# A fused cross-attention and mixture-of-experts layer: the second normalisation and the row scale of the feed-forward spread over other engines

## Chip, cores and metric

The kernel runs on one core of a Trainium2 chip. The metric is the time of one execution in device microseconds (us), as the median of several runs. The engines are called by their names in the profile: PE (TensorE, matrix products), DVE (VectorE), ACT (ScalarE), POOL (GpSimd) and SP (SyncE, which here only issues DMAs). Each engine works through its own instructions in the order in which they stand, and the engines wait for each other by semaphores.

## The reference

A block of 2048 tokens with 256 channels goes through cross-attention against 512 keys (16 heads of 16 channels, operands rounded to 8-bit steps) and then through a feed-forward of 8 experts, of which the router picks one for each token. What the change touches is the second normalisation and the two row scales of the feed-forward:

```python
def _layernorm(x, axis=-1, eps=1e-05):
    m = jnp.mean(x, axis=axis, keepdims=True)
    v = jnp.var(x, axis=axis, keepdims=True)
    return (x - m) / jnp.sqrt(v + eps)
...
    def _act_quant(x):
        s = 127.0 / jnp.clip(jnp.max(jnp.abs(x), axis=-1, keepdims=True), EPS, None)
        return jnp.clip(jnp.round(x * s), -128.0, 127.0) / s
...
    logits = jnp.einsum('bsh,eh->bse', x, router_w)
    idx = jnp.argmax(logits, axis=-1).reshape(-1)
    for e in range(E):
        g = bitlinear(xf, wg[e])
        u = bitlinear(xf, wu[e])
        y = bitlinear(jnp.square(jax.nn.relu(g)) * u, wd[e])
        out = out + jnp.where((idx == e)[:, None], y, 0.0)
...
x = x + _L0_xattn_ref(_layernorm(x, axis=-1), ctx_2048, ...)
x = x + _L0_ffn_ref(_layernorm(x, axis=-1), L0_ffn_router_w, ...)
```

`bitlinear` rounds its input with `_act_quant`, row by row, and its weight to three values.

## The kernel before

The 2048 tokens are 16 tiles of 128 rows. The work of one tile is spread over five turns of a loop: `tile_work(t)` of each engine does the attention of tile `t`, the queries of `t+1` (`ahead`) and the first normalisation of `t+2`, the end of the attention and the second normalisation of `t-1` (`back1`), the gate and up products of `t-2` (`ffn1`) and the down product of `t-3` and `t-4` (`ffn2`, `ffn3`). A turn has eight steps `u`, one for each pair of heads. The order on every engine is written out by hand, and is the same for each tile: four tiles stand alone at either end and eight run in a loop of two turns; after the sixteenth the rest of the last tiles is written out.

One pair of heads goes round all engines. PE writes its scores (L1343) into one of two PSUM banks; DVE takes the row maximum (`maxima`, L861, `s_max`); POOL makes the negative bias of the exponential out of it with two small instructions (`bias`, L669 `nb0` and L673 `nb`); ACT does the two exponentials (`exps`, L547), which also frees the bank for the pair after the next; SP's DMA transposes the result, and PE multiplies it with the values (L1361). In step `u` DVE takes the maximum of pair `u+2`, POOL makes its bias, and ACT does the exponentials of pair `u+1`; pairs 8 and 9 are pairs 0 and 1 of the next tile. All else stands between these instructions.

Second normalisation, for `back1`: DVE adds the residual (L1051, `x2`), takes statistics and aggregates mean and variance (L1056, L1061, `mv2`) in step 4; POOL adds epsilon and takes the power of minus one half (`second_rstd`, L637 and L639, `rstd2`), ahead of `nb0` of pair 7; DVE in step 5 subtracts the mean and multiplies with `rstd2` (`second_norm`, L1066, `ln2`), and in step 6 takes the absolute maximum, the step and its inverse (L1072, L1078, L1083). PE transposes `ln2` (`turn_second_norm`), ACT copies it out (`second_norm_out`, `lnT2`), PE makes the router's logits (`route`), and DVE finds the expert and its mask in step 7 (L1088 to L1104). POOL rounds `ln2` to integers (`input_rounded`, L645 `a_m` and L650 `a_q`), which SP transposes.

Feed-forward row scale: in step 7 DVE multiplies out the hidden values of `ffn1` (`hidden`, L1131, `h`) and takes their absolute maximum (`hidden_max`, L1136), then scales it (`hidden_abs`, L1143, `h_abs`). In step 0 of the next turn, behind the maximum of pair 2, it takes the inverse (`hidden_inverse`, L1148, `h_inv`), makes the row's factor (`hidden_factor`, L1152, `h_mul`), picks the expert's scales (`expert_steps`, `expert_select`, `sel`), multiplies the second half of the masked hidden values of `ffn3` (`by_expert`, L1123, `hm`) and takes the next tile's statistics (L815). POOL in step 0, behind the bias of pair 2, rounds `h` with the factor (`hidden_rounded`, L645 `h_m` and L650 `h_q`); SP's transpose of `h_q` is needed by DVE in step 5 (`hm`, first half).

`after(engine, signal, tile)` is a wait; `carry` is an increment of a semaphore.

## Time and profile before

| what | us |
|---|---|
| median of 3 runs | 391.53 |
| lowest and highest run | 388.87, 392.12 |
| the profiled execution | 392.16 |
| its span, first to last instruction | 390.3 |
| DVE busy in the span | 336.5 |
| PE busy | 320.5 |
| ACT busy | 283.8 |
| POOL busy | 176.1 |

The time of the profiled execution is 1.9 us more than its span, which lies around the span. All rows below are of that one execution, with times from the start of the span. A busy PE is not PE at its peak, since matrix products are pipelined. A DVE or POOL instruction may start a little before the one ahead of it ends. A wait for several semaphores is put down to the one that came last.

### The profile page before, as it was taken

What the parts mean: (1) busy time and instruction counts of PE and PEld (TensorE: products, weight loads), DVE (VectorE), ACT (ScalarE), POOL (GpSimd) and SP (SyncE); (2) the same over time, 40 slices, a digit from 0 to 9 for tenths busy, and PEclk for the clock granted to TensorE, in tenths of its full rate; (3) what the DMA queues carried; (4) which work ended last, traced back from release to release, by engine and by line L of the source; (5) the groups of instructions that cost most, each with busy time, mean ns of one, the idle gap of its engine ahead of it and who ended that gap; (6) DMA issues with size and microseconds to landing.
All of it is one profiled execution on the core that took longest, in us unless ns stands there. A gap on an engine that the chain in (4) does not pass through costs nothing.

```text
span 390.3 us, 8942 instructions
## 1 busy us (share of the span) xinstructions
PE 320.5 (82%) x2434; PEld 174.8 (45%) x2450; DVE 336.5 (86%) x752; ACT 283.8 (73%) x678; POOL 176.1 (45%) x521
## 2 busy tenths in 40 slices
PE   1956798979798889898969889999889888895964
PEld 1542334434445353545445445455445444443632
DVE  5797999999989898989968899899999998985652
ACT  1598698979777787878858778787978888783210
POOL 7322368764444443444434444444454543444211
PEclk9965555559799998989997898999999998988898
DMA  8963566556867767676876666666688677775010
GB/s 252 387 263 71 115 126 102 107 98 135 123 127 106 147 113 153 116 149 116 150 111 125 121 131 122 140 125 137 124 154 132 142 119 140 126 133 87 22 29 27
DMA packets 155752, 50.77 MB, mean 130 GB/s; under 512 B 146429, under 2 KB 153085, under 8 KB 155710
## 3 DMA queue, kind: packets, MB, share of 16 engines
q1 hardware_dynamic: 152990, 43.22, 59.0%
q10 hardware_dynamic: 2720, 7.08, 4.9%
q8 instruction: 15, 0.25, 0.3%
q14 instruction: 27, 0.22, 0.2%
HBM read 12.33 MB, written 2.10 MB: 37 GB/s over the span
## 4 chain that ended last, share of the span: by engine, by line
DVE 32%; PE 19%; ACT 19%; issue 18%; POOL 5%; DMA 2%; ACTq 2%; DVEq 1%; POOLq 0%; SPq 0%
DVE s_max L861 15%; ACT probs L547 12%; PE scores L1343 5%; PE ffn L1421 3%; PE back L1304 3%; POOL nb L673 3%; PE ffn L1463 2%; ACT w_scratch L497 2%; POOL nb L669 2%; ACT maskT L502 2%; DMA wkv_sb<-in_wkv 2%; ACTq L488 1%; PE front L1317 1%; DVE h L1131 1%; ACT qT L502 1%
## 5 line engine op out<-in xcount | busy, mean ns | idle before, releaser
L547 ACT ACTIVATE probs<-scores,nb,q_scale 128x512 uint8<-128x512 f32 x256 | 197.1, 780 | 61.1 <-POOL nb L673 60.4
L861 DVE TENSOR_REDUCE s_max<-scores 128x2 f32<-128x1024 f32 x128 | 154.8, 1210 | 21.3 <-PE scores L1343 16.7
L1343 PE MATMUL scores<-kT,qT 48*128 48x512 bf16 x256 | 91.5, 442 | 26.4 <-ACT probs L547 21.7
L669 POOL TENSOR_TENSOR nb<-s_max,q_nscale 128x2 f32<-128x2 f32 x128 | 32.8, 257 | 145.1 <-DVE s_max L861 138.5
L1343 PEld LDWEIGHTS scores<-kT,qT 48*128 48x128 bf16 x256 | 20.4, 95 | 90.9 <-ACT probs L547 70.3
L1421 PE MATMUL ffn<-gu_w,am 128*128 128x512 bf16 x210 | 58.2, 400 | 2.4 <-issue 1.3
L1361 PEld LDWEIGHTS heads_out<-V,probsT 128*128 128x128 f16 x1024 | 37.7, 99 | 34.0 <-issue 25.9
L547 ACT ACTIVATION_READ_ACCUMULATOR probs<-scores,nb,q_scale 128x1 f32 x256 | 51.4, 201 | 0.0
L1361 PE MATMUL heads_out<-V,probsT 128*128 128x16 f16 x1024 | 46.5, 172 | 2.7 <-DMA probsT<-probs 2.7
L673 POOL TENSOR_TENSOR nb<-nb,ln_levels 128x2 f32<-128x2 f32 x128 | 38.4, 300 | 10.0
L1463 PE MATMUL ffn<-dn_w,hm 128*128 128x256 bf16 x256 | 38.2, 301 | 5.7 <-DVE hm L1123 5.7
L1463 PEld LDWEIGHTS ffn<-dn_w,hm 128*128 128x128 bf16 x256 | 26.2, 107 | 13.5 <-issue 4.7
L1421 PEld LDWEIGHTS ffn<-gu_w,am 128*128 128x128 bf16 x224 | 20.3, 103 | 22.9 <-issue 8.2
L1123 DVE TENSOR_TENSOR hm<-maskT,hT 128x1024 bf16<-128x1024 bf16 x32 | 22.0, 694 | 4.9 <-issue 3.1
L1123 DVE TENSOR_TENSOR am<-maskT,aT 128x1024 bf16<-128x1024 bf16 x32 | 22.1, 692 | 3.3 <-ACT maskT L502 3.3
L1317 PE MATMUL front<-wq_sb,lnT 128*128 128x256 f32 x64 | 23.9, 468 | 0.0
L1304 PE MATMUL back<-wp_sb,attnT 128*128 128x256 f32 x64 | 22.7, 492 | 0.0
L639 POOL TENSOR_TENSOR rstd<-var,minus_half 128x1 f32<-128x1 f32 x32 | 17.8, 557 | 2.5
L502 ACT ACTIVATE qT<-front 128x1024 bf16<-128x1024 bf16 x16 | 16.3, 1020 | 2.0 <-PE front L1327 1.9
L735 POOL TENSOR_SCALAR w_raw<-w_raw,w_inv 128x512 f32<-128x512 f32 x24 | 17.6, 744 | 0.0
L1304 PEld LDWEIGHTS back<-wp_sb,attnT 128*128 128x128 f32 x64 | 13.9, 240 | 1.7
L1304 PE MATMUL back<-rT,lnT 128*128 128x8 f32 x64 | 10.1, 266 | 5.5 <-ACT lnT L502 5.4
(165 smaller groups left out, 482.8 us busy)
## 6 DMA issues: line engine op xcount, KB each, us to landing
w_raw<-in_w_experts ACTq DMA_DIRECT2D x8, 768.0 KB, 10.0
x_ln<-in_x SPq DMA_DIRECT2D x16, 128.0 KB, 2.4
x_res<-in_x SPq DMA_DIRECT2D x16, 128.0 KB, 2.4
probsT<-probs SPq DMA_TRANSPOSE x128, 3.1
out_x<-y SPq DMA_DIRECT2D x16, 128.0 KB, 1.9
ctxT<-in_ctx_t ACTq DMA_DIRECT2D x1, 512.0 KB, 4.6
wkv_sb<-in_wkv SPq DMA_DIRECT2D x1, 512.0 KB, 6.2
bias_row<-in_biases SPq DMA_DIRECT2D x1, 260.0 KB
```

The lines of the kernel that those rows point to most:

```text
L502: nc.scalar.activation(to, bank, func).then_inc(done.sem, 1)
L547: nc.scalar.activation(low[:, j, :, 0], scores[i][:, j, :], ACT.Exp, bias=nb[:, i, j:j + 1], scale=q_scale[:, parity(t), hd:hd + 1], accum ...
L669: nc.gpsimd.tensor_tensor(nb0[:, i, :], s_max[:, i, :], q_nscale[:, parity(t), 2 * pair:2 * pair + 2], ALU.mult) \
L673: nc.gpsimd.tensor_tensor(nb[:, i, :], nb0[:, i, :], ln_levels[:, :], ALU.add) \
L861: nc.vector.tensor_reduce(s_max[:, pair % 2, :], scores[pair % 2][:, :, :], axis=AX.X, op=ALU.max) \
L1123: nc.vector.tensor_tensor(to[:, c, :, :], maskT[:, parity(t), :, :], src[:, c, :].unsqueeze(1).broadcast_to([P, EXPERTS, P]), ALU.mult).th ...
L1304: last = nc.tensor.matmul(to, lhs(c), rhs(c), start=(c == 0 and not biased), stop=(c == DC - 1))
L1317: ins = nc.tensor.matmul(front[:, 0:D], lnT1[:, c, :], wq_sb[:, c, :], start=False, stop=(c == DC - 1))
L1343: last = nc.tensor.matmul(scores[pair % 2][:, j, :], qT[r, parity(t), pair, :], kT[r, pair, :], start=True, stop=True)
L1361: last = nc.tensor.matmul(heads_out[:, hd * HD:(hd + 1) * HD], probsT[:, pair % RING, j * KC + k, :], V[:, k, hd * HD:(hd + 1) * HD], star ...
L1421: last = nc.tensor.matmul(gate_bank(t), am[:, c, e, :], gu_w[:, c, e, :, :].rearrange("p a n -> p (a n)"), start=(i == 0), stop=(i == DC * ...
L1463: last = nc.tensor.matmul(ffn[:, 0:D], hm[:, c, e, :], dn_w[:, c, e, :], start=(i == 0), stop=(i == DC * EXPERTS - 1))
```

## The change

The second normalisation is split. POOL negates the mean (`minus_mean`), and ACT subtracts it (`centre`, in step 5, between the exponentials of pair 6 and the copy of the first normalisation). DVE takes the maximum of `centre` instead of `ln2`; the reciprocal deviation comes in as a one-column factor: POOL makes `step2` (`rstd2` over 127) and `a_mul` (the inverse step times `rstd2`), and rounds `centre` with `a_mul`. PE transposes `centre` for the router, whose choice a positive factor on the row doesn't alter. `hidden_abs` and `hidden_factor` go from DVE to POOL, both in step 0 behind the bias of pair 2 and ahead of `hidden_rounded`; `hidden_inverse` stays on DVE. Two constant columns are set at the start. The core of the diff (the tail's calls move in the same way):

```diff
+            def second_centre(t):
+                after(act, minus_mean_done, t)
+                after(act, lnT2_psum, shift(t, -1))
+                after(act, a_m_done, shift(t, -1))
+                after(act, a_chain, shift(t, -1), 1)
+                nc.scalar.activation(centre[:, :], x2[:, x2_slot(t), :], ACT.Identity, bias=minus_mean[:, :]) \
+                    .then_inc(centre_done.sem, 1)
+
             def mask_out(t):
...
                     if u == 5:
+                        if exists(back1):
+                            second_centre(back1)
                         if exists(ahead2):
...
             def second_rstd(t):
+                after(pool, mv2_done, t)
+                nc.gpsimd.tensor_tensor(minus_mean[:, :], mv2[:, 0:1], minus_one[:, :], ALU.mult) \
+                    .then_inc(minus_mean_done.sem, 1)
                 rstd(t, mv2, mv2_done, var2, var2_done, rstd2, rstd2_done)
+                after(pool, rstd2_done, t)
+                nc.gpsimd.tensor_tensor(step2[:, :], rstd2[:, :], one_127th[:, :], ALU.mult).then_inc(step2_done.sem, 1)
...
             def input_rounded(t):
-                rounded(t, ln2, a_chain, 3, a_inv, a_m, a_m_done, a_q, aT_done, a_q_done)
+                after(pool, a_chain, t, 3)
+                nc.gpsimd.tensor_tensor(a_mul[:, :], a_inv[:, :], rstd2[:, :], ALU.mult).then_inc(a_mul_done.sem, 1)
+                rounded(t, centre, a_mul_done, 1, a_mul, a_m, a_m_done, a_q, aT_done, a_q_done)
...
                     .then_inc(h_scale_done.sem, 1)
+
+            def hidden_abs(t):
+                after(pool, h_chain, t, 1)
+                after(pool, h_scale_done, t)
+                carry(pool, "pool")
+                nc.gpsimd.tensor_scalar(h_abs[:, :], h_max[:, :], h_scale[:, parity(t), :], Q_EPS,
+                                        ALU.mult, ALU.max).then_inc(h_chain.sem, 1)
+
+            def hidden_factor(t):
+                after(pool, h_chain, t, 3)
+                carry(pool, "pool")
+                nc.gpsimd.tensor_scalar(h_mul[:, :], h_inv[:, :], h_scale[:, parity(t), :], 127.0,
+                                        ALU.mult, ALU.mult).then_inc(h_chain.sem, 1)
...
                         if exists(ffn2):
+                            hidden_abs(ffn2)
+                            hidden_factor(ffn2)
                             hidden_rounded(ffn2)
...
-            def second_norm(t):
-                after(dve, rstd2_done, t)
-                after(dve, lnT2_psum, shift(t, -1))
-                nc.vector.tensor_scalar(ln2[:, :], x2[:, x2_slot(t), :], mv2[:, 0:1], rstd2[:, :],
-                                        ALU.subtract, ALU.mult).then_inc(ln2_done.sem, 1)
-
-
             def input_max(t):
-                after(dve, ln2_done, t)
-                nc.vector.tensor_reduce(a_max[:, :], ln2[:, :], axis=AX.X, op=ALU.max,
+                after(dve, centre_done, t)
+                nc.vector.tensor_reduce(c_max[:, :], centre[:, :], axis=AX.X, op=ALU.max,
                                         apply_absolute_value=True).then_inc(a_chain.sem, 1)
             def input_step(t):
                 after(dve, a_chain, t, 1)
+                after(dve, step2_done, t)
                 after(dve, h_scale_done, shift(t, -1))
-                nc.vector.tensor_scalar(a_step[:, :], a_max[:, :], 1.0 / 127.0, Q_EPS / 127.0,
+                nc.vector.tensor_scalar(a_step[:, :], c_max[:, :], step2[:, :], Q_EPS / 127.0,
                                         ALU.mult, ALU.max).then_inc(a_chain.sem, 1)
             def input_inverse(t):
                 after(dve, a_chain, t, 2)
+                after(dve, a_mul_done, shift(t, -1))
                 nc.vector.reciprocal(a_inv[:, :], a_step[:, :]).then_inc(a_chain.sem, 1)
...
-            def hidden_abs(t):
-                after(dve, h_chain, t, 1)
-                after(dve, h_scale_done, t)
-                after(dve, y_scale_done, shift(t, -1))
-                nc.vector.tensor_scalar(h_abs[:, :], h_max[:, :], h_scale[:, parity(t), :], Q_EPS,
-                                        ALU.mult, ALU.max).then_inc(h_chain.sem, 1)
-
             def hidden_inverse(t):
                 after(dve, h_chain, t, 2)
                 nc.vector.reciprocal(h_inv[:, :], h_abs[:, :]).then_inc(h_chain.sem, 1)
-
-            def hidden_factor(t):
-                after(dve, h_chain, t, 3)
-                nc.vector.tensor_scalar(h_mul[:, :], h_inv[:, :], h_scale[:, parity(t), :], 127.0,
-                                        ALU.mult, ALU.mult).then_inc(h_chain.sem, 1)
...
                             expert_steps(ffn1)
-                        if exists(ffn2):
-                            hidden_factor(ffn2)
                         if exists(ffn1):
...
                             by_expert(ffn2, 0, hm, hT, hT_done, hm_done, y_psum)
-                        if exists(back1):
-                            second_norm(back1)
                     if u == 6:
...
                             expert_mask(back1)
-                        if exists(ffn1):
-                            hidden_abs(ffn1)
                     if number(t) == 0 and u == WP_AT:
...
             def turn_second_norm(t):
-                turn_norm(t, back, ln2, ln2_done, lnT2_psum)
+                turn_norm(t, back, centre, centre_done, lnT2_psum)
...
```

Three places show what moves. In the rows, `waits` names the semaphores that an instruction waits for. First DVE at the turn of a tile, step 7 to step 0 (here between the thirteenth and the fourteenth tile), before:

```order
L1104 TENSOR_SCALAR mask<-l_rank,l_top 128x8 [waits maskT_psum,l_chain]
L1143 TENSOR_SCALAR h_abs<-h_max,h_scale 128x1 [waits y_scale_done,h_scale_done,h_chain]
L861 TENSOR_REDUCE s_max<-scores0 128x2 [waits scores_done]
L1148 RECIPROCAL h_inv<-h_abs 128x1 [waits h_chain]
L1109 TENSOR_TENSOR sel_t<-mask,tab 128x16 [waits mask_done]
L1152 TENSOR_SCALAR h_mul<-h_inv,h_scale 128x1 [waits h_chain]
L1114 TENSOR_REDUCE sel<-sel_t 128x2 [waits sel_chain]
L1123 TENSOR_TENSOR hm<-maskT,hT 128x1024
L815 BN_STATS bn1<-x_ln 128x6 [waits x_ln_in1]
L861 TENSOR_REDUCE s_max<-scores1 128x2 [waits scores_done]
```

The same place now:

```order
L1148 TENSOR_SCALAR mask<-l_rank,l_top 128x8 [waits maskT_psum,l_chain]
L910 TENSOR_REDUCE s_max<-scores0 128x2 [waits scores_done]
L1185 RECIPROCAL h_inv<-h_abs 128x1 [waits h_chain]
L1153 TENSOR_TENSOR sel_t<-mask,tab 128x16 [waits mask_done]
L1158 TENSOR_REDUCE sel<-sel_t 128x2 [waits sel_chain]
L1167 TENSOR_TENSOR hm<-maskT,hT 128x1024
L864 BN_STATS bn1<-x_ln 128x6 [waits x_ln_in1]
L910 TENSOR_REDUCE s_max<-scores1 128x2 [waits scores_done]
```

`h_abs` and `h_mul` are gone from DVE; `h_inv` stands where it stood, directly behind the maximum of pair 2, and now waits for POOL.

POOL at the same place, step 0, before:

```order
L669 TENSOR_TENSOR nb0<-s_max,q_nscale 128x2 [waits exp_done,max_done]
L673 TENSOR_TENSOR nb<-nb0,ln_levels 128x2 [waits nb0_done]
L645 TENSOR_SCALAR h_m<-h,h_mul 128x256 [waits h_chain]
L650 TENSOR_SCALAR h_q<-h_m 128x256 [waits h_m_done,hT_done]
L669 TENSOR_TENSOR nb0<-s_max,q_nscale 128x2 [waits exp_done,max_done]
```

The same place now:

```order
L693 TENSOR_TENSOR nb0<-s_max,q_nscale 128x2 [waits exp_done,max_done]
L697 TENSOR_TENSOR nb<-nb0,ln_levels 128x2 [waits nb0_done]
L753 TENSOR_SCALAR h_abs<-h_max,h_scale 128x1 [waits h_chain,h_scale_done]
L759 TENSOR_SCALAR h_mul<-h_inv,h_scale 128x1 [waits h_chain]
L664 TENSOR_SCALAR h_m<-h,h_mul 128x256 [waits h_chain]
L669 TENSOR_SCALAR h_q<-h_m 128x256 [waits h_m_done,hT_done]
L693 TENSOR_TENSOR nb0<-s_max,q_nscale 128x2 [waits exp_done,max_done]
```

The two factors stand between the bias of pair 2 and the rounding; `h_mul` waits for DVE's `h_inv`.

POOL in steps 4 and 5, from the row scale of the next feed-forward to the bias of pair 7, before:

```order
L717 TENSOR_TENSOR c2<-a_step,sel 128x1 [waits sel_done]
L720 TENSOR_TENSOR h_scale<-c1,c2 128x1 [waits c_chain]
L637 TENSOR_TENSOR var2<-mv2,eps 128x1 [waits mv2_done]
L639 TENSOR_TENSOR rstd2<-var2,minus_half 128x1 [waits var2_done]
L669 TENSOR_TENSOR nb0<-s_max,q_nscale 128x2 [waits exp_done,max_done]
L673 TENSOR_TENSOR nb<-nb0,ln_levels 128x2 [waits nb0_done]
```

The same place now:

```order
L743 TENSOR_TENSOR c2<-a_step,sel 128x1 [waits sel_done]
L746 TENSOR_TENSOR h_scale<-c1,c2 128x1 [waits c_chain]
L676 TENSOR_TENSOR minus_mean<-mv2,minus_one 128x1 [waits mv2_done]
L656 TENSOR_TENSOR var2<-mv2,eps 128x1 [waits mv2_done]
L658 TENSOR_TENSOR rstd2<-var2,minus_half 128x1 [waits var2_done]
L680 TENSOR_TENSOR step2<-rstd2,one_127th 128x1 [waits rstd2_done]
L693 TENSOR_TENSOR nb0<-s_max,q_nscale 128x2 [waits exp_done,max_done]
L697 TENSOR_TENSOR nb<-nb0,ln_levels 128x2 [waits nb0_done]
```

`minus_mean` stands ahead of the deviation and `step2` behind it, both ahead of `nb0` of pair 7.

## Rows read from the trace of the kernel before

**Rows 1.** The page, part 1 and the engines of part 4.

```profile
PE 320.5 (82%) x2434; PEld 174.8 (45%) x2450; DVE 336.5 (86%) x752; ACT 283.8 (73%) x678; POOL 176.1 (45%) x521
...
DVE 32%; PE 19%; ACT 19%; issue 18%; POOL 5%; DMA 2%; ACTq 2%; DVEq 1%; POOLq 0%; SPq 0%
```

**Rows 2.** Windows: stretch, length, busy of PE, PEld, DVE, ACT, POOL, then PEclk, DMA, GB/s.

```profile
96.40:177.56 81.16, 71.32 (x578) 37.82 (x581) 72.93 (x163) 64.58 (x157) 36.22 (x121) 0.89 0.72 130
177.56:196.71 19.15, 16.93 (x150) 9.38 (x150) 18.47 (x43) 15.94 (x40) 9.09 (x30) 1.00 0.77 137
...
220.03:280.10 60.07, 54.44 (x445) 30.14 (x448) 55.76 (x125) 48.14 (x118) 27.25 (x90) 0.91 0.67 130
280.10:318.05 37.95, 33.85 (x298) 18.72 (x299) 36.77 (x83) 31.87 (x79) 18.89 (x60) 1.00 0.75 138
```

**Rows 3.** Timeline, all engines, 281.2 to 284: start, length, engine, line, out<-in.

```profile
281.22 0.21 DVE L1143 TENSOR_SCALAR h_abs<-h_max,h_scale 128x1 f32<-128x1 f32 x1
...
281.40 1.22 DVE L861 TENSOR_REDUCE s_max<-scores 128x2 f32<-128x1024 f32 x1
...
282.54 0.15 DVE L1148 RECIPROCAL h_inv<-h_abs 128x1 f32<-128x1 f32 x1
...
282.70 0.20 POOL L669 TENSOR_TENSOR nb<-s_max,q_nscale 128x2 f32<-128x2 f32 x1 [1.90 <-DVE s_max L861]
282.73 0.21 DVE L1152 TENSOR_SCALAR h_mul<-h_inv,h_scale 128x1 f32<-128x1 f32 x1
...
282.93 0.68 DVE L1123 TENSOR_TENSOR hm<-maskT,hT 128x1024 bf16<-128x1024 bf16 x1
282.97 0.69 POOL L673 TENSOR_TENSOR nb<-nb,ln_levels 128x2 f32<-128x2 f32 x1
...
283.65 0.48 POOL L645 TENSOR_SCALAR h_m<-h,h_mul 128x256 f32<-128x256 f32 x1
...
283.87 1.21 DVE L861 TENSOR_REDUCE s_max<-scores 128x2 f32<-128x1024 f32 x1
```

**Rows 4.** Timeline, all engines, 120.3 to 129.2; in brackets the idle time before and its releaser.

```profile
120.47 1.21 DVE L861 TENSOR_REDUCE s_max<-scores 128x2 f32<-128x1024 f32 x1
...
121.83 1.02 ACT L502 ACTIVATE maskT<-back 128x1024 bf16<-128x1024 bf16 x1
121.84 0.20 POOL L669 TENSOR_TENSOR nb<-s_max,q_nscale 128x2 f32<-128x2 f32 x1 [0.44 <-DVE s_max L861]
...
122.74 0.79 ACT L547 ACTIVATE probs<-scores,nb,q_scale 128x512 uint8<-128x512 f32 x1
...
128.94 1.23 DVE L861 TENSOR_REDUCE s_max<-scores 128x2 f32<-128x1024 f32 x1 [0.92 <-PE scores L1343]
```

**Rows 5.** Timeline, all engines, 254.9 to 257.

```profile
255.04 0.55 POOL L639 TENSOR_TENSOR rstd<-var,minus_half 128x1 f32<-128x1 f32 x1
...
256.00 0.49 POOL L669 TENSOR_TENSOR nb<-s_max,q_nscale 128x2 f32<-128x2 f32 x1 [0.40 <-DVE s_max L861]
...
256.36 0.41 DVE L1066 TENSOR_SCALAR ln<-x,mv,rstd 128x256 f32<-128x256 f32 x1
...
256.44 0.39 PE L1343 MATMUL scores<-kT,qT 48*128 48x512 bf16 x1 [0.34 <-ACT probs L547]
...
256.85 0.78 ACT L547 ACTIVATE probs<-scores,nb,q_scale 128x512 uint8<-128x512 f32 x1 [0.19 <-POOL nb L673]
256.87 1.23 DVE L861 TENSOR_REDUCE s_max<-scores 128x2 f32<-128x1024 f32 x1
```

**Rows 6.** Timeline, DVE, 262 to 266: the maximum of pair 3 in a kind A tile.

```profile
264.71 1.22 DVE L861 TENSOR_REDUCE s_max<-scores 128x2 f32<-128x1024 f32 x1 [0.59 <-PE scores L1343]
```

**Rows 7.** Groups by line and shape: busy us, mean ns of one, idle time before.

```profile
L529 ACT ACTIVATE g_square<-g_relu 128x256 f32<-128x256 f32 x16 | 6.7, 417 | 0.7
...
L728 POOL TENSOR_TENSOR y_scale<-h_abs,sel 128x1 f32<-128x1 f32 x16 | 3.1, 191 | 0.0
```

**Rows 8.** Timeline, DVE, 366 to 369: the last tile's second normalisation.

```profile
367.08 0.41 DVE L1066 TENSOR_SCALAR ln<-x,mv,rstd 128x256 f32<-128x256 f32 x1 [0.71 <-POOL rstd L639]
```

More of the change, by code:

```diff
@@ L154, in cross_attention_moe @@
         rstd2 = sb("rstd2", [P, 1], fp32)
-        ln2 = sb("ln2", [P, D], fp32)
+        centre = sb("centre", [P, D], fp32)
+        step2 = sb("step2", [P, 1], fp32)
+        one_127th = sb("one_127th", [P, 1], fp32)
+        minus_one = sb("minus_one", [P, 1], fp32)
+        minus_mean = sb("minus_mean", [P, 1], fp32)
         lnT2 = sb("lnT2", [P, DC, P], fp32)
-        a_max = sb("a_max", [P, 1], fp32)
+        c_max = sb("c_max", [P, 1], fp32)
+        a_mul = sb("a_mul", [P, 1], fp32)
         a_step = sb("a_step", [P, 1], fp32)
@@ L274, in cross_attention_moe @@
         rstd2_done = signal("rstd2_done")
-        ln2_done = signal("ln2_done")
+        centre_done = signal("centre_done")
         lnT2_psum = signal("lnT2_psum")
@@ L279, in cross_attention_moe @@
         a_chain = signal("a_chain", 3)
+        minus_mean_done = signal("minus_mean_done")
+        a_mul_done = signal("a_mul_done")
+        step2_done = signal("step2_done")
         a_m_done = signal("a_m_done")
@@ L613, in _ @@
             mask_out(NEXT_LAST)
+            second_centre(LAST)
             second_norm_out(LAST)
@@ L771, in _ @@
             run(pool, tile_work)
+            hidden_abs(THIRD_LAST)
+            hidden_factor(THIRD_LAST)
             hidden_rounded(THIRD_LAST)
@@ L778, in _ @@
             input_square(LAST)
+            hidden_abs(NEXT_LAST)
+            hidden_factor(NEXT_LAST)
             hidden_rounded(NEXT_LAST)
@@ L781, in _ @@
             hidden_scale(LAST)
+            hidden_abs(LAST)
+            hidden_factor(LAST)
             hidden_rounded(LAST)
@@ L789, in _ @@
             nc.vector.memset(minus_half[:, :], -0.5)
+            nc.vector.memset(one_127th[:, :], 1.0 / 127.0)
+            nc.vector.memset(minus_one[:, :], -1.0)
             nc.vector.memset(eps[:, :], LN_EPS)
@@ L1250, in _ @@
             sums_inverse(LAST)
-            hidden_factor(THIRD_LAST)
             by_expert(FOURTH_LAST, 1, hm, hT, hT_done, hm_done, y_psum)
@@ L1260, in _ @@
             by_expert(NEXT_LAST, 1, am, aT, aT_done, am_done, gu_psum)
-            second_norm(LAST)
             input_max(LAST)
@@ L1275, in _ @@
             hidden_max(NEXT_LAST)
-            hidden_abs(NEXT_LAST)
             by_expert(LAST, 0, am, aT, aT_done, am_done, gu_psum)
             hidden_inverse(NEXT_LAST)
-            hidden_factor(NEXT_LAST)
             by_expert(LAST, 1, am, aT, aT_done, am_done, gu_psum)
@@ L1285, in _ @@
             hidden_max(LAST)
-            hidden_abs(LAST)
             hidden_inverse(LAST)
-            hidden_factor(LAST)
             result(NEXT_LAST)
```

## The prediction, made before the result was known

> **What bounds the kernel now.** I began with the page's first part and its chain of waits [rows 1]. VectorE (DVE) is the busiest engine at 86%, yet its share of the chain that ended last is only 32%, with PE and ACT at 19% each and 18% "issue". So no engine alone sets the time; the limit passes from one to another within a tile, and what an edit is worth depends on its place. I therefore cut the steady part into tiles, from one start of `h` (L1131) to the next [rows 2]. The reader is to see three kinds. Kind B: four tiles in 81.16 us, 20.3 us each, mean granted clock 0.89; the tile from 196.71 to 220.03 and the two after 318.05 behave alike, which makes seven. Kind A: three tiles in 60.07 us, 20.0 us each, clock 0.91. Kind C: the single tile of 19.15 us and the two in 37.95 us, 19.0 us each, full clock, DVE busy 97% of the time (36.77 of 37.95).
>
> Then I read the timeline of all engines where the diff acts. At the turn of a tile (step 7 to step 0) DVE runs `h_abs`, the maximum of pair 2, `h_inv`, `h_mul`, `sel`, `hm`, the statistics and the maximum of pair 3 without a gap in a kind C tile [rows 3]: the next maximum starts at 283.87 because DVE gets there then. In kind A the same maximum waits 0.59 us more for PE's scores [rows 6]. In kind B the chain leaves DVE at pair 2 and goes `nb`, exponentials, `maskT`, exponentials of pair 3, PE at low clock, and DVE waits 0.92 us for the scores of pair 6 [rows 4].
>
> **The change part by part.**
>
> *Feed-forward row scale (h_abs, h_mul to POOL).* DVE loses two instructions a tile, whose places are 0.18 us wide (281.22 to 281.40) and, with `sel` beside it, 0.20 (282.73 to 282.93), of which I give `h_mul` 0.13 [rows 3]. But `h_inv` stays on DVE, directly behind the maximum of pair 2, and POOL makes `h_abs` only behind `nb0` and `nb` of that same pair, which wait for that same maximum. So DVE, in order, now stands still for a round trip. In [rows 3]: the maximum ends at 282.62; `nb0` starts 0.08 later, at 282.70, `nb` 0.27 after that; `nb` then took 0.69 because `hm` was running on DVE; `nb0` beside it took 0.20, and with DVE idle I give `nb` that too, to 283.17. `h_abs` on POOL, a tensor_scalar with one column, has no row. Bounds: 0.19 us, a one-column tensor_tensor on POOL [rows 7], and 0.48 us, a 256-column tensor_scalar there [rows 3]; below nothing is excluded since it is a new instruction in the path. One column is nearer the first, and I take 0.20: 283.37. The way back to DVE I give the same 0.08 as the way there, so `h_inv` starts at about 283.45, not 282.54: 0.91 us late. Less the place of `h_mul`, `hm` and all behind it are 0.78 late. Behind it wait `sel`, `hm`, the statistics, the maximum of pair 3, and through that POOL's and ACT's work for pair 3. Without `h_abs` the maximum of pair 2 may start earlier, by 0.18 if the scores are there; I take 0.12, which leaves 0.66 us.
>
> *A gain inside it:* `nb` of pair 2 is no longer held by `hm`, 0.49 us, so the exponentials of pair 2 start that much earlier. `h_mul` on POOL in its turn meets `hm`, which starts right behind `h_inv`, and `h_m`, `h_q` come about 0.9 us later; `hT` is needed only five steps on, so this I cost at nothing (if that cover were gone, 0.9 us a tile).
>
> The Trainium skill, page "SBUF — State Buffer", section "Who interferes with whom", says that a DVE instruction with two SBUF inputs and a GpSimd instruction that reads SBUF exclude each other for the whole instruction, whichever comes second waiting. The row agrees in one direction: `nb` 0.69 beside `hm`, against 0.20 [rows 3]. By the rule taken both ways a POOL factor that starts first would hold back `hm` by up to its own length, some 0.2 us a tile more by the estimate for `h_abs` above; by the rows alone that is nothing, and the sum leaves it out.
>
> *Second normalisation.* DVE loses `ln2`, 0.41 us [rows 5], sixteen times. What waits behind it is the maximum of the next tile's pair 0. It started at 256.87; PE ended its scores at 256.83 (256.44 plus 0.39), and those wait for ACT. So the 0.41 us come out of a stretch where DVE would wait anyway: worth nothing in kinds A and C. In kind B DVE comes early there, but its next maximum waits for PE again. ACT gains `centre`, 256 columns, priced as the square of the same size, 0.42 us [rows 7], ahead of the exponentials of pair 7, where ACT idled only 0.19 us [rows 5]: 0.2 us late if the rest holds. POOL gains `minus_mean` and `step2` between the aggregate and `nb0` of pair 7: two times about 0.19 us, one of them dependent. `rstd` ended at 255.59 and `nb0` started at 256.00, so there is 0.41 us of room, but `step2` now falls under `hm`, where `nb0` took 0.49 [rows 5]; both then end with `hm`, and `nb` comes 0.1 to 0.15 us later. The two delays lie side by side. I take 0.15 us a tile for the second normalisation in kinds A and C; the bounds are 0 and 0.35. `a_mul` puts about 0.27 us ahead of `a_m`, into an idle stretch of POOL; SP's transpose of `a_q` moves by as much, with tiles to spare.
>
> *Sum.* Kind C: 0.66 and 0.15, 0.8 us each, three tiles: 2.4. Kind A: DVE reaches pair 3 some 0.8 us later, of which 0.59 was a wait for PE [rows 6]: 0.2 each, three tiles: 0.6. Kind B: the maximum of pair 3 at 120.47 goes to about 121.25 and ends 122.46; `nb0` after 0.16 (the row's distance), `nb` 0.27 later and 0.20 long: 123.09, while ACT started that exponential at 122.74 behind `maskT` [rows 4]. What the earlier pair 2 gave is lost in this wait and 0.35 us more; with the pair 7 delay 0.45 each in four tiles: 1.8. The first tile of kind B and the two near the end have one or two fewer instructions on DVE there: 0.1 in all. At the start, where DVE is full with weights, `ln2` gives 0.3 back once. At the end, the last tile's normalised rows waited 0.71 us for POOL's power [rows 8], which `centre` doesn't need: 0.5 back; against it `h_abs` and `h_mul` of the last two tiles cross engines twice, 0.2 and 0.4: plus 0.1. Together 2.4 + 0.6 + 1.8 + 0.1 - 0.3 + 0.1 = 4.7 us. The profiled execution took 392.16 us (span 390.3 and 1.9 around it), so 396.9 us. That execution lies 0.6 above the median of the three runs, 391.53; against the median the forecast is 1.4% slower. A measurement of this kernel can tell about 1% from no change.
>
> **The rivals.**
>
> *Absorbed.* The DVE bubble falls where kinds A and B wait for PE later (0.59 and 0.92 us), and pair 2's earlier exponentials make good the rest; only kind C pays. 392.16 + 2.4 - 0.3 + 0.1 = 394.4. For it: those idle times are in the rows. Against: in kind B pair 3's exponentials feed the very PE stretch that DVE waits for. Chance 0.28.
>
> *The clock.* Kind B has a mean granted clock of 0.89, that is, part of each tile at the lower of the two levels, behind PE's wait for `maskT` and pair 3; kind C has 1.00 [rows 2]. The bubble makes PE wait longer at that place. If kind C tiles become like kind B they lose the difference of the two, 20.3 less 19.0 or 1.2 to 1.3 us each, on top: 396.9 + 3.7 = 400.6. Against: kind C has the same waits of PE in the same order and stays at full clock now. Chance 0.20.
>
> *Faster.* `nb` of pair 2 is released 0.49 us earlier and the maximum before it 0.18; if POOL answers within the time that `maskT` covers anyway, seven kind B tiles gain up to 0.67 each: 392.16 - 4.7 - 0.3 = 387.2. It decides from the point at which `h_inv` starts less than about 0.35 us late; by the rows above the round trip alone is longer, which speaks against it. The Trainium skill, "Perfetto Trace Analysis", section "Optimizing Scalar/DVE Operations", says that offloading from a saturated DVE to Scalar or GpSimd may make sense; here DVE is near saturation in kind C only, and there it is the round trip that lands on it. Chance 0.10.
>
> **How the numbers follow.** The forecast, 396.9, has 0.42, and its own range, from `h_abs` at 0.19 or 0.48 us and the second normalisation at 0 or 0.35, is 395 to 399.5. Slower by over 1%: the clock's 0.20 and 0.38 of the forecast's, 0.58. Within 1%: absorbed 0.28, 0.04 of the forecast's and 0.02 of the faster case, 0.34. Faster by over 1%: 0.08. The range reaches from 390.5 to 401.5; it leaves out most of the faster case and the worst of the clock.
>
> **What would show it.** Right: in every tile DVE idle of 0.8 to 1.0 us before `h_inv`, released by POOL's `h_abs`; `nb` of pair 2 at about 0.2 us; the maximum of pair 0 still released by PE; ACT idle before pair 7's exponentials gone in kinds A and C. Wrong: no idle time before `h_inv`, or that idle time with unchanged tile lengths (absorbed), or kind C tiles with a clock below 1 (the clock), or `centre` with a wait of its own.

## The result, and the profile after

The changed kernel took 399.69 us (median of 5 runs, 397.46 to 402.11), beside 390.44 us for the kernel before, run five times beside it: ratio 1.0237, interval 1.0202 to 1.0271, slower. Ratios here and below are of fast runs alone; only e2 had slow ones, three of its twelve, and with them the quotient of its medians is 1.011. The profiled execution took 402.11 us, span 400.2, against 392.16 and 390.3 before. The forecast was 396.9: right sign, and too small by 2.8 us against the median, 5.2 against the profiled execution on which its sum was built.

The page of the changed kernel, part 1 and the engines of part 4, answers to [rows 1]:

```profile
PE 327.6 (82%) x2434; PEld 178.3 (45%) x2450; DVE 330.7 (83%) x706; ACT 290.3 (73%) x694; POOL 195.3 (49%) x601
...
DVE 29%; PE 20%; issue 20%; ACT 19%; POOL 9%; DMA 1%; DVEq 1%; POOLq 1%; ACTq 0%; SPq 0%
```

DVE lost 46 instructions and 5.8 us of work, POOL gained 19.2, and POOL's share of the chain rose from 5% to 9%. The stretches from one `h` to the next (columns as in [rows 2]) follow. A granted clock of 1.00 is the upper of its two levels (2.4 GHz), 0.50 the lower (1.2 GHz); 0.92 over a tile of 20 us means that about 3 of them went at the lower. Of the changed kernel:

```profile
97.42:180.95 83.53, 71.32 (x578) 38.15 (x581) 71.73 (x152) 65.96 (x161) 41.28 (x141) 0.90 0.71 126
180.95:201.25 20.30, 18.21 (x150) 10.12 (x150) 18.12 (x40) 16.34 (x41) 10.30 (x35) 0.92 0.71 130
201.25:222.18 20.93, 18.23 (x150) 9.99 (x150) 18.22 (x39) 16.46 (x41) 10.42 (x36) 0.92 0.64 127
222.18:283.09 60.91, 54.69 (x446) 30.25 (x448) 54.41 (x116) 49.01 (x121) 31.14 (x106) 0.92 0.64 129
283.09:324.12 41.03, 36.09 (x298) 19.68 (x299) 36.15 (x77) 32.90 (x81) 21.22 (x71) 0.92 0.69 127
324.12:343.91 19.79, 17.69 (x146) 9.46 (x145) 17.62 (x36) 16.14 (x40) 9.50 (x33) 0.91 0.79 118
343.91:365.27 21.36, 17.65 (x137) 9.80 (x138) 13.74 (x30) 14.69 (x36) 9.17 (x31) 0.71 0.70 125
365.27:400.20 34.93, 23.85 (x137) 14.92 (x135) 15.53 (x44) 5.31 (x10) 9.49 (x27) 0.79 0.10 26
```

and the stretches of the kernel before that [rows 2] leave out:

```profile
196.71:220.03 23.32, 19.00 (x150) 10.26 (x150) 18.55 (x43) 16.10 (x40) 9.08 (x30) 0.85 0.64 117
318.05:338.02 19.97, 17.39 (x146) 9.10 (x145) 17.77 (x39) 15.74 (x39) 8.60 (x28) 0.91 0.76 126
338.02:356.49 18.47, 15.29 (x137) 8.54 (x138) 14.11 (x33) 14.07 (x35) 7.82 (x25) 0.91 0.75 130
356.49:390.30 33.81, 21.82 (x137) 14.25 (x135) 17.24 (x51) 4.80 (x9) 7.06 (x18) 0.85 0.11 29
```

Subtracted pair by pair: up to the first `h` +1.0; the first four tiles +2.4 (0.6 of it in the very first); the kind C tile at 180.95 +1.15; the tile with the loop's turn (20.93 for 23.32) -2.4; the three kind A tiles +0.8; the two kind C tiles +3.1; then -0.2, +2.9 and +1.1 for what follows the last `h` of the loop. Together +9.9. Two things stand out: no tile is left at full clock, and one stretch became shorter by 2.4 us, which the prediction didn't have.

The turn of a tile in the changed kernel, DVE, POOL and one line each of ACT and PE (start, length, engine, line, out<-in; in brackets the idle time before and its releaser), answers to [rows 3]:

```profile
284.30 1.23 DVE L910 TENSOR_REDUCE s_max<-scores 128x2 f32<-128x1024 f32 x1
...
285.61 0.20 POOL L693 TENSOR_TENSOR nb<-s_max,q_nscale 128x2 f32<-128x2 f32 x1 [1.81 <-DVE s_max L910]
285.88 0.20 POOL L697 TENSOR_TENSOR nb<-nb,ln_levels 128x2 f32<-128x2 f32 x1
286.11 0.78 ACT L563 ACTIVATE probs<-scores,nb,q_scale 128x512 uint8<-128x512 f32 x1 [0.77 <-POOL nb L697]
286.17 0.30 POOL L753 TENSOR_SCALAR h_abs<-h_max,h_scale 128x1 f32<-128x1 f32 x1
286.51 0.16 DVE L1185 RECIPROCAL h_inv<-h_abs 128x1 f32<-128x1 f32 x1 [0.98 <-POOL h_abs L753]
...
286.87 0.68 DVE L1167 TENSOR_TENSOR hm<-maskT,hT 128x1024 bf16<-128x1024 bf16 x1
286.88 0.81 POOL L759 TENSOR_SCALAR h_mul<-h_inv,h_scale 128x1 f32<-128x1 f32 x1 [0.40 <-DVE h_inv L1185]
...
286.97 0.61 PE L1363 MATMUL scores<-kT,qT 48*128 48x512 bf16 x2
...
287.81 1.21 DVE L910 TENSOR_REDUCE s_max<-scores 128x2 f32<-128x1024 f32 x1
```

Read it downward: the maximum ends at 285.53, `nb0`, `nb` and `h_abs` follow one another on POOL, and DVE, which has `sel`, `hm` and the statistics ready, does nothing for 0.98 us. The chain of waits in this tile takes the same road. The tile is one at low clock (20.08 us, 0.92), and PE ends the scores for the next maximum only at 287.58. So DVE would have waited for them here in any case, and only some 0.2 us of the stand are lost: in e3 below, without the stand, DVE waits 0.79 us for PE at this place in a tile of nearly the same clock (0.91), and starts this maximum 4.50 us behind `h`, here 4.72. In the full-clock tile of [rows 3] PE was done with these scores 0.6 us before DVE came at 283.87, row of the kernel before:

```profile
282.89 0.39 PE L1343 MATMUL scores<-kT,qT 48*128 48x512 bf16 x2
```

Over the kernel (waits of DVE: total, times, longest):

```profile
DVE s_max L910 <- PE scores L1363: 18.9, 34, 2.0
DVE h_inv L1185 <- POOL h_abs L753: 14.3, 15, 1.1
```

### The profile page after: what moved, and what is told of

Read it like the earlier page. It is cut to its first block, busy times and chain, and to the rows that moved or that the text cites. A ratio compares the mean times of both kernels' runs of the same rounds, so it can differ in the third digit from the quotient of the medians.

```text
span 400.2 us, 9041 instructions
## 1 busy us (share of the span) xinstructions
PE 327.6 (82%) x2434; PEld 178.3 (45%) x2450; DVE 330.7 (83%) x706; ACT 290.3 (73%) x694; POOL 195.3 (49%) x601
## 4 chain that ended last, share of the span: by engine, by line
DVE 29%; PE 20%; issue 20%; ACT 19%; POOL 9%; DMA 1%; DVEq 1%; POOLq 1%; ACTq 0%; SPq 0%
DVE s_max L910 13%; ACT probs L563 13%; PE scores L1363 4%; PE back L1324 4%; POOL nb L697 2%; POOL nb L693 2%; PE scores L1324 2%; PE ffn L1483 2%; PE front L1337 2%; PE ffn L1441 2%; DVE am L1167 2%; DVE hm L1167 2%; ACT lnT L510 1%; PE scores L1441 1%; DVE q_max L881 1%
## 5 line engine op out<-in xcount | busy, mean ns | idle before, releaser
L910 DVE TENSOR_REDUCE s_max<-scores 128x2 f32<-128x1024 f32 x128 | 154.9, 1211 | 19.2 <-PE scores L1363 18.9
L1363 PE MATMUL scores<-kT,qT 48*128 48x512 bf16 x256 | 89.6, 445 | 28.9 <-ACT probs L563 22.0
L693 POOL TENSOR_TENSOR nb<-s_max,q_nscale 128x2 f32<-128x2 f32 x128 | 28.5, 222 | 123.9 <-DVE s_max L910 118.6
L1483 PE MATMUL ffn<-dn_w,hm 128*128 128x256 bf16 x256 | 41.7, 315 | 4.0 <-DVE hm L1167 4.0
L697 POOL TENSOR_TENSOR nb<-nb,ln_levels 128x2 f32<-128x2 f32 x128 | 32.5, 254 | 10.0
L1483 PEld LDWEIGHTS ffn<-dn_w,hm 128*128 128x128 bf16 x256 | 27.3, 112 | 14.8 <-issue 4.7
L1441 PEld LDWEIGHTS ffn<-gu_w,am 128*128 128x128 bf16 x224 | 19.7, 102 | 24.1 <-issue 8.3
L1337 PE MATMUL front<-wq_sb,lnT 128*128 128x256 f32 x64 | 27.4, 527 | 0.0
L1324 PE MATMUL back<-wp_sb,attnT 128*128 128x256 f32 x64 | 23.3, 502 | 0.0
```

Source lines behind the costliest of these rows:

```text
L693: nc.gpsimd.tensor_tensor(nb0[:, i, :], s_max[:, i, :], q_nscale[:, parity(t), 2 * pair:2 * pair + 2], ALU.mult) \
L697: nc.gpsimd.tensor_tensor(nb[:, i, :], nb0[:, i, :], ln_levels[:, :], ALU.add) \
L910: nc.vector.tensor_reduce(s_max[:, pair % 2, :], scores[pair % 2][:, :, :], axis=AX.X, op=ALU.max) \
L1324: last = nc.tensor.matmul(to, lhs(c), rhs(c), start=(c == 0 and not biased), stop=(c == DC - 1))
L1337: ins = nc.tensor.matmul(front[:, 0:D], lnT1[:, c, :], wq_sb[:, c, :], start=False, stop=(c == DC - 1))
L1363: last = nc.tensor.matmul(scores[pair % 2][:, j, :], qT[r, parity(t), pair, :], kT[r, pair, :], start=True, stop=True)
```

## The experiments

The theory was the round trip: the loss of the row scale is DVE's stand before `h_inv`, due to the place of `h_abs` in POOL's order. Rivals: the second normalisation costs as much; or POOL's work beside DVE costs wherever it stands. All ratios are to the kernel before, run beside it on the same chip, five rounds each (e9 and e10 on another chip than e1 to e8). The profile columns are of one execution of each kernel. "Stop" is an idle time of about 3 us on DVE at the turn of the loop, "fetch" the packets of the instruction queue q14 on the page, "full" the tiles of the thirteen that the windows show at a granted clock of 1.00. The waits of `h_inv` are those for POOL; a "no" leaves out 0.8 us in the tail, behind the last tile of the loop, in e3, e5, e6, e8 and e9.

| kernel | ratio (interval) | h_inv waits | DVE instr. | stop, us | fetch | full |
|---|---|---|---|---|---|---|
| before | 1 | no | 752 | 3.03 | 27 | 3 |
| the change | 1.0237 (1.0202 to 1.0271) | 14.3 us | 706 | none | 22 | 0 |
| e1 row scale alone | 1.0213 (1.0167 to 1.0259) | 14.2 us | 720 | none | 21 | 3 |
| e2 second norm alone | 1.0087 (1.0055 to 1.0118) | no | 738 | 2.82 | 27 | 3 |
| e3 both, h_abs early | 1.0000 (0.9967 to 1.0032) | no | 706 | none | 22 | 6 |
| e4 h_mul alone | 1.0026 (0.9999 to 1.0052) | no | 736 | 3.22 | 27 | 6 |
| e5 row scale, early | 0.9913 (0.9879 to 0.9947) | no | 720 | none | 21 | 7 |
| e6 h_abs alone, early | 1.0019 (0.9994 to 1.0045) | no | 736 | 3.77 | 28 | 5 |
| e7 before, h_inv held | 1.0314 (1.0279 to 1.0350) | no | 791 | 3.10 | 27 | 0 |
| e8 as e3, step2 late | 0.9942 (0.9914 to 0.9970) | no | 706 | none | 22 | 4 |
| e9 as e5, filled | 1.0013 (0.9976 to 1.0050) | no | 768 | 3.16 | 28 | 5 |
| e10 the change, filled | 1.0331 (1.0276 to 1.0386) | 14.2 us | 754 | 2.93 | 28 | 0 |

**e1, the row scale alone.** The change without its second normalisation.

```diff
             def hidden_abs(t):
-                after(dve, h_chain, t, 1)
...
+                after(pool, h_chain, t, 1)
...
-                            hidden_abs(ffn1)
...
+                            hidden_abs(ffn2)
+                            hidden_factor(ffn2)
                             hidden_rounded(ffn2)
```

> The kernel before with the row scale alone moved: h_abs and h_mul on POOL as in the change, the second normalisation left on DVE. Theory 1, the round trip (DVE stands still before h_inv until POOL's h_abs): h_inv idle 0.9 to 1.1 us in every tile, no tile left at full clock, and most of the loss of the change is here, ratio to the kernel before 1.015 to 1.022. Theory 2, the second normalisation carries as much as the row scale (centre ahead of pair 7's exponentials): here only 1.005 to 1.012. Theory 3, POOL's h_mul beside DVE's hm is what costs: also 1.015 or more here, but then the kernel with h_mul alone moved shows it too.

Measured 1.0213. The wait stands at `h_inv`, 14.2 us in all, and the loss is nearly that of the whole change. One part of the expectation missed: three tiles stayed at full clock. They give the price of the wait by itself, windows of two of them:

```profile
139.01:159.16 20.15, 17.08 (x150) 9.22 (x150) 18.38 (x41) 16.04 (x40) 9.77 (x32) 1.00 0.70 132
159.16:179.60 20.44, 17.09 (x151) 9.21 (x150) 18.42 (x40) 16.02 (x40) 9.77 (x32) 1.00 0.71 130
```

Against 19.0 to 19.15 of kind C [rows 2] that is 1.0 to 1.4 us a tile with no change of clock.

**e2, the second normalisation alone.**

```diff
-                            second_norm(back1)
...
+                            second_centre(back1)
...
+                nc.gpsimd.tensor_tensor(minus_mean[:, :], mv2[:, 0:1], minus_one[:, :], ALU.mult)
...
+                nc.gpsimd.tensor_tensor(step2[:, :], rstd2[:, :], one_127th[:, :], ALU.mult)
```

> The kernel before with the second normalisation alone split: centre on ACT, minus_mean, step2 and a_mul on POOL, ln2 gone; h_abs and h_mul stay on DVE. Theory 1: 0.1 to 0.15 us a tile at pair 7, nothing gained from ln2 in the loop, 0.3 to 0.5 us gained at the start and at the end: ratio 0.997 to 1.005. Theory 2: 1.010 or more. If the 0.41 us of ln2 did come back anywhere: 0.985 to 0.995.

Measured 1.0087, 3.4 us, above the range of the first theory and below that of the second. Two of its full-clock tiles took 38.53 us, 19.27 each. The maximum of pair 0 waits 0.42 and 0.46 us for PE there: the place that `ln2` left is a wait, as forecast. Together with e1 (whose 3 us stop is gone, see below) the parts add to more than the whole: 0.021 and 0.009, and 0.009 for the stop (e10 less the change), are 0.039, where the whole with the stop back is 0.0331 (e10). The difference is no larger than the intervals together, so whether the two delays hide each other is not shown.

**e3, both parts, h_abs early.** The same instructions on the same engines; only POOL's order differs.

```diff
                     if u == 0:
                         if exists(ffn2):
-                            hidden_abs(ffn2)
                             hidden_factor(ffn2)
...
                             input_square(back1)
+                        if exists(ffn1):
+                            hidden_abs(ffn1)
```

> The changed kernel with one thing different: POOL makes h_abs at the end of the tile before, ahead of the bias of pair 2 instead of behind it, so that it lies under DVE's maximum of pair 2. Same instructions on the same engines. Theory 1: no idle time before h_inv (under 0.1 us), kind C tiles of about 19 us at full clock again, ratio to the kernel before 0.985 to 1.003. Theory 2: at least 1.008, as the second normalisation is unchanged. Theory 3: at least 1.012, as h_mul still runs beside hm.

Measured 1.0000: the loss of the row scale is gone. The 1.0000 is not free of the second normalisation, though: this kernel, as the change, has lost the stop (0.9%, see e9 and e10), and with the stop added it would be near 1.009, where e2 is. The timeline of DVE and POOL at the turn of one of its tiles:

```profile
257.99 0.30 POOL L753 TENSOR_SCALAR h_abs<-h_max,h_scale 128x1 f32<-128x1 f32 x1 [0.41 <-DVE h_max L1180]
258.09 1.22 DVE L910 TENSOR_REDUCE s_max<-scores 128x2 f32<-128x1024 f32 x1
259.23 0.15 DVE L1185 RECIPROCAL h_inv<-h_abs 128x1 f32<-128x1 f32 x1
...
259.58 0.68 DVE L1167 TENSOR_TENSOR hm<-maskT,hT 128x1024 bf16<-128x1024 bf16 x1
259.75 0.56 POOL L697 TENSOR_TENSOR nb<-nb,ln_levels 128x2 f32<-128x2 f32 x1
```

`h_abs` takes its 0.30 us under the maximum of pair 2, and `h_inv` starts as that ends. `nb` of pair 2 is again held by `hm` (0.56 us), so the gain that the change had there is given up as well. Yet this tile, at full clock and with `ln2`, `h_abs` and `h_mul` gone from DVE, took 19.14 us:

```profile
256.88:276.02 19.14, 17.06 (x151) 9.35 (x150) 18.04 (x40) 16.21 (x41) 10.12 (x36) 1.00 0.67 137
```

The kind C tiles of before took 19.0 to 19.15. DVE was busy 97% of those [rows 2], and some 0.4 us less work on it bought nothing that shows, with `centre` added on ACT.

**e4, h_mul alone on POOL.**

```diff
-                            hidden_factor(ffn2)
...
+                            hidden_factor(ffn2)
                             hidden_rounded(ffn2)
```

> The kernel before with h_mul alone on POOL; h_abs stays on DVE. Theory 1: h_inv does not wait, DVE saves about 0.06 to 0.13 us a tile, h_m and h_q come about 0.9 us later on POOL and nobody waits for them: ratio 0.994 to 1.003. Theory 3: h_mul is held by hm to 0.7 to 0.8 us, POOL's bias of pair 3 comes late and the tiles grow: 1.010 or more.

Measured 1.0026: the crossing of `h_mul` costs nothing that can be told from zero. It was not held by `hm` here, as it came when `hm` was over (0.26 us).

**e5 and e6, the early place without the second normalisation**, with `h_mul` on POOL (e5) and on DVE (e6). The edit is that of e3, on the kernel of e1 and on the kernel before.

> The kernel before with the row scale alone on POOL, and h_abs at the early place (end of the tile before, ahead of the bias of pair 2); ln2 stays on DVE. Theory 1, the round trip alone made the loss of the row scale: no wait at h_inv, tiles like those of the kernel with both parts and h_abs early, less the 0.1 to 0.3 us that centre costs on ACT: ratio 0.985 to 0.997. Rival, POOL's extra instructions cost something wherever they stand: 1.003 or more. A second reading under test: the 3 us in which DVE stands still once, at the turn of the loop, are there in the kernels with 736 and more DVE instructions and gone in those with 720 and fewer; this one has 720, so gone, and 3 us of the ratio are that.

> As the last, but h_mul stays on DVE too: h_abs alone on POOL, early. DVE loses 0.2 us a tile ahead of the maximum of pair 2, h_m comes as early as in the kernel before. If DVE's 0.2 us count in full-clock tiles: about 0.1 to 0.2 us a tile, ratio 0.992 to 1.000. DVE has 736 instructions here, so the 3 us stop at the loop's turn should still be there; if it is gone, the count of instructions is not what decides it.

e5 measured 0.9913 and is faster than both kernels. Beside e1, with the same instructions and the stop gone in both, the place of `h_abs` alone makes 3.0%. e6 measured 1.0019, above the 0.992 to 1.000 that 0.2 us less work on DVE in each tile was to give. The stop was gone in e5 (720 DVE instructions) and there in e6 (736). That left open whether e5 gains by its tiles or by the stop alone; e9 answers it.

**e7, DVE held without POOL.** The kernel before, with three reductions whose results nobody reads.

```diff
+            def hold(n):
+                for i in range(n):
+                    nc.vector.tensor_reduce(junk[:, i:i + 1], h[:, :], axis=AX.X, op=ALU.max)
...
                         if exists(ffn2):
+                            hold(3)
                             hidden_inverse(ffn2)
```

> The kernel before with nothing moved, and three extra reductions of h (each 0.41 us long, about 0.33 apart) on DVE between the maximum of pair 2 and h_inv, their results unused: h_inv about 1.0 us late by DVE's own work, without POOL. Theory 1, only DVE's lateness at this place counts: nearly the loss of the kernel with the row scale alone, which is 1.021 and has the 3 us stop at the loop's turn gone; with that stop still there 1.020 to 1.032. Rival, it is the crossing to POOL and the work there: under 1.010.

Measured 1.0314; `h_inv` starts about 1.0 us later than before (1.3 in two tiles). With the stop still there it is to be set beside e10 (1.0331) and beside e1 with the stop added (1.0213 and 0.009): the same loss. DVE's own lateness of about 1.0 us at this place does all that the crossing did, as far as these intervals tell; POOL is needed only as what DVE waits for.

**e8, step2 behind nb of pair 7**, otherwise e3.

```diff
-                nc.gpsimd.tensor_tensor(step2[:, :], rstd2[:, :], one_127th[:, :], ALU.mult)
...
+                    if u == 5:
+                        if exists(back1):
+                            second_step(back1)
```

> The kernel with both parts and h_abs early, with step2 on POOL moved behind nb of pair 7. Theory 1a, what the second normalisation costs is ACT's time for centre ahead of the exponentials of pair 7: no change, ratio 0.997 to 1.004 as without the move, and the exponentials of pair 7 start as late as there. Theory 1b, it is nb0 of pair 7 held behind step2 under hm: 0.1 to 0.2 us a tile better, 0.991 to 0.996.

By its time this lies between the two expectations (0.9942, an interval that just meets that of e3). The traces are clearer. Timeline of ACT and POOL before the exponentials of pair 7 in a full-clock tile, first e3:

```profile
271.49 0.63 POOL L680 TENSOR_TENSOR step<-rstd,one_127th 128x1 f32<-128x1 f32 x1
...
271.93 0.52 ACT L533 ACTIVATE centre<-x,minus_mean 128x256 f32<-128x256 f32 x1
...
272.33 0.39 ACT L510 ACTIVATE lnT<-front 128x256 f32<-128x256 f32 x1
272.35 0.19 POOL L697 TENSOR_TENSOR nb<-nb,ln_levels 128x2 f32<-128x2 f32 x1
272.59 0.80 ACT L563 ACTIVATE probs<-scores,nb,q_scale 128x512 uint8<-128x512 f32 x1
```

then e8:

```profile
273.13 0.52 ACT L533 ACTIVATE centre<-x,minus_mean 128x256 f32<-128x256 f32 x1
...
273.41 0.19 POOL L699 TENSOR_TENSOR nb<-nb,ln_levels 128x2 f32<-128x2 f32 x1
273.53 0.40 ACT L510 ACTIVATE lnT<-front 128x256 f32<-128x256 f32 x1
...
273.79 0.80 ACT L563 ACTIVATE probs<-scores,nb,q_scale 128x512 uint8<-128x512 f32 x1
```

`nb` comes earlier (0.38 us ahead of the exponentials instead of 0.24), and the exponentials start 0.66 us behind `centre` in both; both tiles take 19.14 us. So at pair 7 of these tiles ACT's time for `centre` and `lnT` is the limit, not POOL. Where the 0.6% between the ratios of e3 and e8 comes from is not settled; their medians, 389.91 and 389.05, differ by 0.2%.

**e9 and e10, the stop.** Three one-column memsets a tile on DVE, about 0.06 us each, whose results nobody reads, added to e5 and to the change.

```diff
+            def fill(n):
+                for i in range(n):
+                    nc.vector.memset(junk[:, i:i + 1], 0.0)
...
+                    if u == 3:
+                        fill(3)
```

> The kernel with the row scale alone on POOL and h_abs early (ratio 0.9913), with three one-column memsets a tile added on DVE behind am, their results unused, so that DVE has as many instructions as before again. Theory, the 3 us stop of DVE at the loop's turn comes with the number of DVE instructions: it is back (2.8 to 3.8 us), and the ratio is 0.997 to 1.005 (3 us are 0.008; the memsets themselves, about 0.06 us each, 0 to 0.005). Rival, the stop went for another reason and the tiles themselves became shorter: no stop, 0.991 to 0.996.

> The changed kernel with the same three memsets a tile on DVE. Theory: the 3 us stop is back, and with it the loss that it hid: ratio 1.029 to 1.037, against 1.0237 of the change. Rival: no stop, 1.022 to 1.028.

e9 measured 1.0013, e10 1.0331: the stop came back in both, and with it 0.9 to 1.0%. The memsets' own time does not show: six tiles of the changed kernel have their low clock close behind `h` and take 20.1 to 20.3 us, and so do six of e10. Timeline of DVE at the turn of the loop, in the kernel before:

```profile
201.07 1.23 DVE L861 TENSOR_REDUCE s_max<-scores 128x2 f32<-128x1024 f32 x1 [3.03 <-issue]
```

in the change:

```profile
202.79 1.22 DVE L910 TENSOR_REDUCE s_max<-scores 128x2 f32<-128x1024 f32 x1 [0.33 <-PE scores L1363]
```

and in e10:

```profile
204.43 1.22 DVE L911 TENSOR_REDUCE s_max<-scores 128x2 f32<-128x1024 f32 x1 [2.93 <-issue]
```

"Issue" means that DVE waited for nothing that the profile shows. (In e2 the profile puts the same stop down to PE's scores.) So the change costs 3.3%, of which some 0.9% is given back with the stop, and e5 is faster than the kernel before by the stop alone, as far as these intervals tell.

## Why the prediction came out as it did, step by step

- **The stand of DVE before `h_inv`: right, and a little small.** Forecast idle 0.8 to 1.0 us, seen 0.98 to 1.10 in the tiles of the loop. `nb` of pair 2 took the forecast 0.20. `h_abs` took 0.30 where I took 0.20, and it starts 0.09 behind the end of `nb`, which I had left out; `h_mul`'s place on DVE gave back about 0.04, not 0.13. The step "which leaves 0.66 us" is therefore 0.95 at `hm` in the tile shown, and 1.0 to 1.1 in the others. e1, e5 and e7 show that this is the cause of the row scale's loss: with the stand it is there, with the same instructions and no stand it is not, and a stand of DVE's own makes it without POOL.
- **Kind B and A absorb part: right.** Six of the thirteen tiles took 20.1 to 20.3, as long as kinds A and B before. Their low clock lies at the turn, where PE is late for pair 3 by itself, as in the tile shown, and DVE's wait for the scores of pair 6 (0.92, [rows 4]) is gone. In three others (21.27, 21.06 and 20.95) the low clock lies later and waits behind pair 3 are there again. The tile with the loop's turn has it early and took 20.93 all the same, 0.33 of it a wait for PE at the turn. Forecast 1.8 and 0.6, seen 2.4 (nothing in one tile and 0.6 to 0.9 in three, the one with the loop's turn counted without its stop) and 0.8.
- **Kind C: the term that failed.** Forecast 0.8 each, 2.4 in all; seen 4.2 (1.15, 1.07 and 2.01). The sum priced the stand at 0.66, and at full clock it costs 1.0 to 1.4 (e1), 3.0 to 4.2 in three tiles. All three tiles are at 0.92 now, as the clock rival said, but in two of them that adds next to nothing: they took 20.30 and 20.08, e1's full-clock tiles 20.15 to 20.44. By itself the low clock has a price of 0.7 (e2, two neighbours: 19.27 at full clock, 19.99 with a low stretch at the turn). Here the low stretch and the stand lie at the same place, 1 to 5 us behind `h`, and cover each other. Only in the third tile (20.95) the low stretch lies 9 to 12 us behind `h` and comes on top. So the rival's time, 400.6, is close to the result by luck: it adds 1.25 to the stand in each of the three. The four kernels with a late `h_inv` have 3 full-clock tiles among 52 (0, 3, 0 and 0); the other eight have 39 among 104. That they go together is shown, by one execution of each; what lets the clock fall is not.
- **The last loop tile: missed.** I gave it, the one before and the first 0.1 together. It took 21.36 us for 18.47, and some twelve of these us lie at a low clock, ten of them in one stretch, windows of the changed kernel:

```profile
346.00:356.00 10.00, 9.47 (x56) 5.09 (x54) 7.02 (x13) 7.15 (x19) 4.55 (x13) 0.51 0.64 128
356.00:365.27 9.27, 6.50 (x64) 3.56 (x62) 4.67 (x11) 5.47 (x15) 3.83 (x14) 0.87 0.72 106
```

  In the kernel before the low clock lasts only from about 340 to 344. e1 and e7 have the same tile of 21.35 and 21.24 us, e10 one of 18.91; of the kernels without a late `h_inv`, e2 and e5 have one of 19.8 and 19.7, the others 18.5 to 18.6. So the long low stretch goes with the late `h_inv` in three kernels of four; that it follows from it is not shown.
- **The second normalisation: right in the loop, missed behind it.** `ln2` is worth nothing, since the next maximum waits 0.47 for PE. `centre` starts where ACT had 0.19 us to spare and delays pair 7. I took 0.15 a tile in kinds A and C; full-clock tiles of e2 take 19.27 for 19.0 to 19.15, 0.1 to 0.3 more. That is not the 3.4 us that e2 costs: its profiled execution is 4.1 us longer than that of before, 0.8 of it ahead of the first `h`, 0.6 in the next twelve tiles together, 1.4 in the last loop tile and 1.3 in the tail. The term "`step2` now falls under `hm`" is true (0.63 us), and no time was lost by it at pair 7 (e8).
- **The tail: missed.** Forecast 0.1, seen 1.1. Up to the first of the last two `am` the tail is 0.45 us shorter than before, 16.48 us against 16.93 from `h`. `a_m` takes 1.42 us there beside two `hm`, and `am` waits for its transpose:

```profile
381.75 0.69 DVE L1167 TENSOR_TENSOR am<-maskT,aT 128x1024 bf16<-128x1024 bf16 x1 [1.29 <-DMA aT<-a_q]
```

  That costs only 0.16 us, as ACT ends `maskT` at 381.59. The loss lies behind it: PE's gate and up products for the last tile took 5.31 us at a clock of 0.68, before 3.63 at full clock. Windows of before, then of the changed kernel:

```profile
374.17:377.80 3.63, 3.58 (x15) 1.48 (x16) 1.22 (x4) 0.00 (x0) 1.64 (x5) 1.00 0.09 23
382.50:387.81 5.31, 5.26 (x15) 1.87 (x16) 1.63 (x5) 0.00 (x0) 1.65 (x6) 0.68 0.14 39
```

  Of these 1.7 us 1.0 comes back ahead of the last `h`, and behind it 0.9 are added, with 0.56 of waiting at the last `h_inv` (and 0.24 at the one two tiles before; forecast for the crossings 0.2 and 0.4). The 6.1 us from this `am` on are at a clock of 0.72 in all five kernels with the second normalisation moved and at 1.00 in the seven others. So the low clock there goes with that part; what lets it fall is not shown.
- **The start: not seen.** 0.3 was to come back; the first `h` is 1.0 us later. In e7, whose start is that of the kernel before, it is 0.7 later (97.12), and in e10, whose start is that of the change but for the memsets, 0.1 (96.52). So this differs from execution to execution.
- **The stop: not in the sum at all.** The prediction counted the tile from 196.71 among kind B, "behave alike", though it took 23.3 us. Its 3.03 us of "issue" were in the trace and went unread. Had it stayed, the change would have cost 12 to 13 us (e10: 1.0331), nearly three times the sum. That the sum came within the range is in part luck: terms that were too small by 8 us in all, and a gain of 3 us that was not in it.

Added up as forecast against seen: kinds B, A and C 4.8 against 7.4; the very first tile and the last two 0.1 against 3.3; start -0.3 against 1.0; tail 0.1 against 1.1; the stop 0 against -3.0: 4.7 against 9.9.

## What to carry to other kernels

Before a small step moves to another engine while its consumer stays, look at what stands ahead of it in that engine's order: if that waits for the work just ahead of the consumer, the whole round trip lands on the consumer's engine, and a place one wait earlier takes the loss away (e1 and e5, 1.0213 against 0.9913 with the same instructions). A busy share of 97% does not say that less work buys time; the wait that ends last does. When one tile of a loop is longer than its like, find out why before it enters a class, as a few instructions more or less may move it by more than the edit under study.
